# A Mamba-style mixer: the scan begun when its first quarter is ready, the later quarters' softplus terms made inside the scan loop

### What does this kernel compute?

```
xr = x @ W_in;  xi, res = split(xr)
u = silu(conv1d(xi) + conv_b)                 # 256 channels, 4 taps
delta_r, Bm, Cm = split(u @ W_x)              # 8, 16, 16 columns
delta = softplus(delta_r @ W_dt + b_dt)
A = -exp(A_log)
h = exp(delta * A) * h + delta * Bm * u       # scan over 1024 tokens, 16 states a channel
y = sum over states of h * Cm;  y = (y + u * D) * silu(res);  out = y @ W_out
```

### What was edited?

It does the following.
- Only quarter 0 goes through the softplus before the loop, on ScalarE and VectorE; `small_term(0)` moves from GpSimd to VectorE.
- relu of quarter 1 and `bc_rest(1)` stand on VectorE just ahead of scan(0); relu(2) stands between scan(0) and scan(1), and relu(3) between scan(2) and weigh(1). All three pre-activations of quarters 1 to 3 now use pair 3, which is also y's pair, so `delta_in(2)` waits for relu(1), `delta_in(3)` for relu(2), and `add_y(0)` for relu(3).
- For quarters 1 to 3, w = 1 + e and 1 - w are made on ScalarE (Identity with a bias), each of exp, w, log w, 1 - w behind one decay of the iterations n = 3 to 6. GpSimd makes (1 - w) + e (`rounding`), adds it to log w (`small_term`), and finishes delta and du behind its products n = 8, 10, 12 and 14 (before: three steps, at n = 3, 5 and 8).
- `bc_split(1)` stands on VectorE behind weigh(20).
- SP stores and spreads the B rows of batch 0 first, those of batch 1 after the ring's first four.
- One table that holds Exp and Log is loaded once (`preload_act_table_set`), in place of three loads.
- Work tiles that shared the ring's memory (`sp_w`, `bc_r`, `bc_p2`, `b_rows`) go into tiles no longer used: `xT`, `b2all`, `expand`, `zero`.

The diff, cut:

```diff
-        U_PAIR, GATE_PAIR, DELTA_PAIR, BC_PAIR = (0, 1, 0, 3), (2, 3, 2, 2), (0, 3, 2, 0), (1, 1)
+        U_PAIR, GATE_PAIR, DELTA_PAIR, BC_PAIR = (0, 1, 0, 3), (2, 3, 2, 2), (0, 3, 3, 3), (1, 1)
...
+            store_b(0)
+            sp.wait_ge(s_("b_rows_stored"), 16)
+            for k in range(HRING):
+                spread_b(k)
+            store_b(1)
+            sp.wait_ge(s_("b_rows_stored"), 2 * 16)
+            for k in range(HRING, SCANS):
+                spread_b(k)
...
+            def rounding(q):
+                pool.wait_ge(s_("sp_c"), q + 1)
+                g.tensor_tensor(du[:, q, :], sp_w, du[:, q, :], ALU.add).then_inc(s_("sp_small"), 1)
+
             def small_term(q):
...
-                if q + 1 < B * DT and n == 3:
+                if q + 1 < B * DT and n == 8:
+                    rounding(q + 1)
+                if q + 1 < B * DT and n == 10:
                     small_term(q + 1)
-                if q + 1 < B * DT and n == 5:
+                if q + 1 < B * DT and n == 12:
                     finish_delta(q + 1)
-                if q + 1 < B * DT and n == 8:
+                if q + 1 < B * DT and n == 14:
                     finish_du(q + 1)
...
+            sc.preload_act_table_set("natural_log_exp_and_others")
             act.wait_ge(s_("rate_step"), 1)
             sc.activation(alog[:, :, :], alog[:, :, :], ACT.Exp).then_inc(s_("rate_step"), 1)
+            absolute(0)
             exp_abs(0)
+            log_w(0, sp_w0)
+            absolute(1)
+            bc_low(1)
             bc_part1(1)
-            exp_abs(1)
-            exp_abs(2)
-            bc_part2(1)
-            exp_abs(3)
-            for q in range(B * DT):
-                act.wait_ge(s_("sp_exp"), q + 1)
-                act.wait_ge(s_("sp_w_ready"), q + 1)
-                sc.activation(sp_l[:, q, :], sp_w[:, q, :], ACT.Ln).then_inc(s_("sp_ln"), 1)
...
+            decay(0)
+            decay(1)
+            act.wait_ge(s_("bc_rest"), 2)
+            bc_rows(1)
+            absolute(2)
+            decay(2)
+            absolute(3)
+            for k in range(3, SCANS):
+                decay(k)
+                q, n = k // ST_N, k % ST_N
+                if q + 1 < B * DT and n == 3:
+                    exp_abs(q + 1)
...
+                if q + 1 < B * DT and n == 6:
+                    one_minus(q + 1)
+                if k == 8:
+                    bc_part2(1)
...
             scan(0)
             for k in range(SCANS):
+                if k == 0:
+                    relu(2)
                 if k + 1 < SCANS:
                     scan(k + 1)
+                if k == 1:
+                    relu(3)
                 weigh(k)
+                if k == 20:
+                    bc_split(1)
...
+            pe.wait_ge(s_("bc_rest"), 2)
+            pe.wait_ge(s_("b_ready"), 2)
             spread_c(0)
+            pe.wait_ge(s_("sp_relu"), 3)
+            delta_in(3)
             for k in range(SCANS):
                 pe.wait_ge(s_("hc_ready"), k + 1)
                 if k + 1 < SCANS:
                     spread_c(k + 1)
+                if k == 0:
+                    pe.wait_ge(s_("sp_relu"), B * DT)
                 add_y(k)
```

More of the change, by code:

```diff
@@ L497, in _, with store_b, spread_b @@
                         .then_inc(s_(f"picked{gi}"), 16)
-            for b in range(B):
-                sp.wait_ge(s_("bc_1"), 2 * b + 1)
+            def store_b(b):
+                sp.wait_ge(s_("b_ready"), b + 1)
                 sp.dma_start(b_rows_d[b], b_rows[0:ST_N, b * L:(b + 1) * L]).then_inc(s_("b_rows_stored"), 16)
-            sp.wait_ge(s_("b_rows_stored"), B * 16)
-            for k in range(SCANS):
+            def spread_b(k):
                 if k >= HRING:
@@ L931, in _ @@
             silu_u(2)
+            bc_low(0)
+            bc_rows(0)
             bc_part1(0)
@@ L1294, in bc_rest @@
                 sl = slice(b * L, (b + 1) * L)
[L1295 to L1296 removed]
+                dve.wait_ge(s_("bc_1"), b + 1)
+                v.tensor_tensor(bc_r[b][0:96, :], pair[BC_PAIR[b]][0:96, :], bc_parts[0:96, sl], ALU.subtract)\
                     .then_inc(s_("bc_rest"), 1)
```

102 lines of the change are left out of this document (56 added, 46 removed).

### What did one profiled run look like?

The page is one execution under the profiler, slowest core; times in us unless marked ns, Lnnn a source line. Parts: engine busy times, 40 slices in busy tenths (PEclk is TensorE's granted clock), DMA queues, the critical chain, the costliest instruction groups (busy, mean ns, idle before and its releaser), DMA issues.

```text
span 949.8 us, 12352 instructions
## 1 busy us (share of the span) xinstructions
PE 755.1 (80%) x3660; PEld 303.5 (32%) x3660; DVE 729.9 (77%) x1155; ACT 488.9 (51%) x595; POOL 394.2 (42%) x510
## 2 busy tenths in 40 slices
PE   6369999999999999988939994963767676677883
PEld 3112222222222222245717872421222222223521
DVE  4589999999999999736202123878999999998677
ACT  3137777777777777753303232794332323232564
POOL 3526533322333322003743444007987787662000
PEclk9669999999999999986979997975998989999997
DMA  5652222212122214101123324023553434430131
GB/s 127 213 205 55 50 57 56 53 49 55 51 55 56 54 47 101 41 24 50 54 72 96 105 86 117 0 95 106 181 177 133 162 127 163 162 116 1 44 89 45
DMA packets 57431, 83.79 MB, mean 88 GB/s; under 512 B 16211, under 2 KB 35078, under 8 KB 57382
## 3 DMA queue, kind: packets, MB, share of 16 engines
q1 hardware_dynamic: 44450, 66.19, 23.2%
q0 software_dynamic: 9472, 11.09, 4.1%
q10 hardware_dynamic: 3460, 5.89, 1.7%
HBM read 63.58 MB, written 16.16 MB: 84 GB/s over the span
## 4 chain that ended last, share of the span: by engine, by line
PE 42%; DVE 32%; issue 12%; POOL 5%; ACT 5%; DMA 2%; SPq 1%; DVEq 0%; ACTq 0%; POOLq 0%
DVE arena L1090 13%; PE pair L1502 10%; PE pair L1490 7%; DVE arena L1349 7%; PE pair L1585 7%; DVE arena L1343 5%; PE pair L1694 4%; PE pair L1683 4%; POOL slot_x_d L675 3%; POOL arena L740 1%; ACT xnum L302 1%; DVE ln_stats L272 1%; PE pair L1527 1%; PE pair L1752 1%; PE pair L1854 1%
## 5 line engine op out<-in xcount | busy, mean ns | idle before, releaser
L1090 DVE TENSOR_REDUCE arena<-pair 128x1 f32<-128x512 f32 x512 | 327.3, 686 | 24.9 <-PE pair L1492 21.6
L799 ACT ACTIVATE arena<-pair 128x1024 f32<-128x1024 f32 x256 | 248.2, 1021 | 93.5 <-PE pair L1502 93.4
L740 POOL TENSOR_TENSOR arena<-arena 128x1024 f32<-128x1024 f32 x64 | 149.9, 2352 | 47.2 <-DVE arena L1343 42.9
L1343 DVE TENSOR_TENSOR_SCAN arena<-pair,arena 128x1024 f32<-128x1024 f32 x64 | 146.3, 2286 | 2.6 <-POOL arena L740 2.6
L959 ACT ACTIVATE pair<-arena,alog 128x1024 f32<-128x1024 f32 x64 | 71.5, 1118 | 148.2 <-DVE arena L1343 148.2
L1810 PE MATMUL pair<-arena,ident 128*128 128x512 f32 x256 | 128.7, 627 | 11.7 <-DVE arena L1355 11.7
L1585 PE MATMUL pair<-arena 128*32 128x512 f32 x1024 | 136.4, 605 | 0.6 <-ACT arena L799 0.6
L1502 PE MATMUL pair<-arena 99*128 99x512 bf16 x512 | 134.7, 385 | 0.1
L1490 PE MATMUL pair<-arena 64*128 64x512 bf16 x256 | 102.6, 401 | 33.7 <-DVE arena L1090 23.0
L1492 PE MATMUL pair<-arena 64*128 64x512 bf16 x256 | 102.6, 401 | 0.0
L1801 PE MATMUL pair<-arena,sel 96*128 96x512 bf16 x128 | 40.6, 400 | 73.3 <-DVE arena L1349 65.5
(11 more groups left out here) (261 smaller groups left out, 957.2 us busy)
## 6 DMA issues: line engine op xcount, KB each, us to landing
arena<-b_rows_d SPq DMA_DIRECT2D x64, 512.0 KB, 3.7
arena<-in_L_ffn_w SPq DMA_DIRECT2D x16, 256.0 KB, 2.9
arena<-q_parts_d SPq DMA_DIRECT2D x32, 96.0 KB
arena<-q_parts_d POOLq DMA_DIRECT2D x32, 96.0 KB, 2.3
arena<-k_parts_d SPq DMA_DIRECT2D x32, 96.0 KB
arena<-xT SPq DMA_DIRECT2D x12, 256.0 KB
slot_x_d<-zero ACTq DMA_DIRECT2D x4, 645.0 KB, 8.2
arena<-slot_x_d SPq DMA_DIRECT2D x8, 322.5 KB, 3.9
```

The lines of the kernel that those rows point to most:

```text
L740: g.tensor_tensor(dBu[:, k % HRING, :], du[:, q, :], Bs[:, k % HRING, :], ALU.mult)\
L799: sc.activation(probs[:, kt % NPROB, :], st_pair[kt % 2][:, :], ACT.Exp, scale=SCALE)\
L1090: v.reduce_max(mx[:, mslot, n // 2, n % 2:n % 2 + 1], ring_bank[item % 3], AX).then_inc(s_("ring_read"), 1)
L1343: v.tensor_tensor_scan(hh[:, k % HRING, :], dA_pair[k % 2][:, :], dBu[:, k % HRING, :], 0.0, ALU.mult, ALU.add)\
```

### What were the times without the change?

| what | us |
|---|---|
| median of 3 runs | 955.26 |
| lowest, highest | 953.34, 956.22 |
| the profiled execution, whole | 951.42 |
| its span, first to last instruction | 949.8 |
| head of the mixer up to the first dBu | about 600 to 648.62 |
| scan loop, first scan to last finish_y | 651.09 to about 880 |

### What was predicted before the run?

VectorE was taken to bound the loop, after a head of VectorE and ScalarE steps. The terms -9.85 - 3.2 + 4.0 = -9.05 us took 955.26 to 946.2 us, range 941 to 953.

### What happened to the run time?

Change in run time: -0.53%.

The changed kernel takes 947.99 us (median of 10 runs, 943.69 to 949.35); the kernel before, run beside it, 952.46 (10 runs, 948.86 to 956.22). The ratio is 0.9947, with a 95% interval from 0.9935 to 0.9959: a gain of about 5 us. The forecast was 946.2, with a range of 941 to 953. The time lies in the range and the sign is right, but the gain is little more than half of the 9.05 us of the sum. That the time came so near is partly luck with the starting point: the median of the first three runs of before, 955.26, was 2.8 us above that of ten.

A forecast was written before the change was run, and what follows sets the result against it.

The forecast's parts named there:

- The start of the loop: Head through scan(4): first product 14.3 us earlier, partly lost to relus and waits in the first four scans; -9.85 us.
- ScalarE's and GpSimd's new steps in the loop: Loop iterations: four added ScalarE instructions and GpSimd's extra steps per quarter fit in their slack; cost nothing.
- The loop's end of a quarter: finish_y closing quarters 0 to 2: two 2.85 us multiplications fall to the short length; -3.2 us, bounds 0 and 3.2.
- the short case: finish_y's multiplication at quarter 2 of the kernel before: 1.24 us, with GpSimd's instruction ending 0.16 after its start.
- `bc_split(1)`: Copy and subtraction on VectorE behind weigh(20), waiting for GpSimd: +4.0 us, between 2.0 and 6.3.
- the middle case: bc_split(1): GpSimd's next product gets in between copy and subtraction, so the subtraction waits 2.3 us; about 4.2 us together.
- Rival 1: GpSimd out of step: finish_y stays long, bc_split costs 6.3, TensorE slow longer; 953.7 at worst, likelier 950; chance 0.2.
- its third part: First scans: TensorE stays slow for two iterations more, 2 us less gain.
- Rival 2: Loop's first scans wait for more than seen, such as batch 1's B rows; about -2 us, 953; chance 0.06.
- rival 3: GpSimd becomes the loop's bound if its instructions take longer; 963.4 us at 25% longer; chance 0.04.

The follow-up runs named there:

- Experiment 4: Changed kernel plus 16 matmuls of constants, whose result nobody reads, on TensorE between bc(1) and delta_in(2): 944.35 us, 0.9932 of before.
- experiment 5: Changed kernel plus four unused GpSimd multiplications of 512 columns in each of quarters 0 to 2: 947.93 us, 0.9956 of before.
- Experiments 1 and 2: 1: changed kernel with finish_y at n == 0, 943.6 us; 2: kernel before with GpSimd's three later steps at n = 9, 11, 13, 950.04 us.

### Why was the prediction half right?

- **The start of the loop: right in mechanism, one term too small.** -9.85 was forecast and -8.98 measured. Product 0 came 5.29 us behind c (forecast 634.3 - 629.13 = 5.2), scan(0) at 7.75 (636.8 - 629.13 = 7.67). relu(2) waited 1.24 (1.1). Of the 0.87 us that are missing, 0.1 was there at scan(0). The rest are terms of TensorE at half clock: `delta_in` took 3.78, not 3.5, which made relu(2) 0.2 later, and weigh(2) came 3.75 us behind scan(3), not 3.2. relu(3) did not wait, as forecast. The 3.5 us lie even under the 3.62 us of the four passes in the earlier trace rows, of which only part ran at half. Experiment 4 shows that a `delta_in(2)` at nearly full speed is worth 1.75 us here.
- **ScalarE's and GpSimd's new steps in the loop: right, free.** GpSimd had at least 5 us a quarter to spare (experiment 5).
- **The loop's end of a quarter: the failed step.** The prediction counted "Gain 2 x 1.6 = 3.2 us" for the multiplications and named nothing as late next. The multiplications did shorten, by 3.19. But the stall that went had been covering another: TensorE's 3.90 us pause for the read of y, and its return at half clock with `add_y(16)` in front of the spread that `weigh` needs. The stretches from scan to weigh grew by 2.91. The kernel before gave the hint in a row that was on the table: quarter 2, the short case of the earlier trace rows, had a `weigh` that waited 0.8 us, the only one in the earlier trace rows. I read the two 1.24 and 2.85 as a difference of the port alone, and did not ask why the only TensorE wait of the loop stood just behind the short one. Experiments 1 and 2 show both halves: with y read earlier, so that the long pause stands behind `add_y(16)`, the wait goes (-3.83), and without the cover, on the kernel before, the gain shrinks to about 0.3.
- **`bc_split(1)`: right.** +4.08 against +4.0, and in the way that was given the middle case. The copy waited for the rounding and took 0.65, the next product started at 720.06, ahead of the subtraction, and the subtraction took 3.25 and ended 1.07 us after the product (720.06 + 2.54). The Trainium skill's rule in "SBUF — State Buffer", section "Who interferes with whom", an exclusive lock that goes to whoever issues first, agrees with these three rows.
- **Rival 1** (likely end 950) comes near the measured time, but by another way: none of the `finish_y` multiplications was long and `bc_split` did not cost 6.3. Only its third part, TensorE slow for longer, happened, and at another place. **Rival 2** (the start is not there) and **rival 3** (GpSimd) did not happen. Nothing in the study tried rival 2 by itself; what speaks against it is scan(0) in the trace of after (7.75 us behind c against 7.67 forecast) and that no scan behind it waited for GpSimd.

### What carries over to other kernels?

Before a stall is counted as a gain, look at what the other engines do in the same stretch. If the profile holds a place without that stall, read what waits there: here the one short multiplication of before already had the 0.8 us wait behind it. What a pause of TensorE costs depends on what stands behind it. Late in the order, the read of y put a slow `add_y` between the pause and the spread that VectorE waits for; one iteration earlier TensorE pauses nearly as long (0.58 + 2.62 us), is slow behind it more often than not, and nobody waits. So put the reader of an accumulator as early as its data allow, and first behind a pause what the other engines need next. Work that one engine does ahead of another meets it in a different iteration than its index says.
